# A two-layer transformer block with two expert stages: expert steps taken in pairs, the shared expert's down-projection split around them, and the combine moved into the same block

## The chip, the cores and the metric

One core of a Trainium2 chip runs the whole program. The metric is the device time of one execution in microseconds (us), median of three runs. Five engines work side by side: PE (matrix multiply), DVE (VectorE), ACT (ScalarE), POOL (GpSimd) and SP (it issues DMAs here). Everything is float32 unless said otherwise.

## The reference, cut to what matters

The input is `x` of 4 x 256 tokens of 256 numbers. Four layers add to it: a latent attention, an expert layer, a rotary attention, and the same expert layer again. Only the expert layer is touched by the change, and it runs twice ("first" and "second" stage below):

```
gu = x @ se_gate_up_w.T
shared = silu(gu[:, :704]) * gu[:, 704:] @ se_down_w.T
shared = shared * sigmoid(x @ shared_gate_w.T)
probs = softmax(x @ gate_w.T)                    # 60 experts
weights, sel = top_k(probs, 4)
for each expert e:                               # I = 176
    gu_e = x @ w13[e].T
    h = silu(gu_e[:, :I]) * gu_e[:, I:]
    acc += cw[:, e] * (h @ w2[e].T)
x = x + shared + acc                             # x here is normalised first
```

## The kernel before, in words

The four layers are "phases" of `build`; `experts` (L890) writes an expert layer. It has three blocks; a block ends with a barrier of all engines, and each engine drains its work before it.

**The routing block** (L1035 to L1264). The logits, the four best experts of each token and the tables of the tiles are computed. The 4096 (token, expert) pairs are sorted by expert into tiles of `SLOT` = 32 rows; four tiles make a step, and there are `STEPS` = 47 steps, enough for the worst case. For this input the tiles fill a little over 39 steps in the first stage and exactly 39 in the second (157 and 156 tiles, counted from the reference); the last steps, to number 46, hold nothing and are computed all the same. In the same block the up-projection of the shared expert runs in 12 "units" (`shared_up(n)` on PE, L1082; SiLU and a copy on ACT, L1154 and L1155; the product on POOL, `shared_h(n)`, L1050). Units 0 to 8 (`EARLY` = 9) come ahead of the "listing": eight groups of matmuls (L1134) that turn 0/1 tables (`in_row`, `in_step` from DVE, L1253 and L1255; `with_value` from POOL, L1067) into `ids` (which token row goes to which slot), `dest` and `wts`. Units 9 to 11 follow it. When `ids` is there, POOL issues the first four gathers (`gather`, L956) of normalised rows, and then makes the last three products. When the table of experts is there (`row_ready`), SP starts the loads of the first 16 experts' weights.

**The steps block** (L1286 to L1500). Weights lie in a ring of `RING` = 16 experts (`w13`, `w2`), 544 KB for an expert. SP issues the load of expert r (`load_expert`, L940) when the last step that used expert r - 16 is through (`down_done`), and behind it waits for the landing of expert r - 4 (`confirm_expert`, L951; `w_ready` tells the others), so at most five are in flight. A step k does this:

- POOL gathers 128 rows (`xg`, 4 buffers), issued when step k - 4 has been turned;
- PE turns them (`turn_x`, two transposes, L1329), DVE copies them out (`copy_x`, L1464);
- PE multiplies with gate and up (`gate_up`, L1342 and L1347): each of the four tiles sits in its own 32 columns of the array, so four matmuls of four experts run side by side. A step reads up to four experts; lane 0 reads the ring itself, the other three read copies made by DVE (`near_up`, `near_down`, two lanes, L1473 and L1482) and ACT (`far_up`, `far_down`, one lane, L1409 and L1417), three deep;
- ACT takes SiLU of the gate half (`silu`, L1425), DVE multiplies it with the up half and the weights `wts` (`gate`, L1490);
- PE turns the result (`turn_h`, L1358), ACT copies it (`copy_h`, L1431), PE multiplies with down (`down`, L1370 and L1375), ACT copies the result (`copy_y`, L1439, 3 buffers `y`), POOL scatters it to memory (`scatter`, L1305).

The order on each engine is written out by hand. PE's is `turn_x(k+1)`, `gate_up(k)`, `turn_h(k-1)`, `down(k-2)` (L1383 to L1391). ACT's is `silu(k)`, `copy_h(k-1)`, `far_down(k)`, `copy_y(k-2)`, `far_up(k+2)`. DVE's is `copy_x(k+1)`, `near_up(k+1)`, `gate(k)`, `near_down(k)`. POOL ends with a wait for all scatters (L1317).

**The combine block** (L1511 to L1554). SP loads for each of 8 tiles t of 128 tokens the four rows of each token (`yk`, 512 KB, 4 buffers, L1518). PE does the shared expert's down-projection, `bank[t] = shT @ se_down` (L1533, 96 matmul records for the 8 tiles). DVE folds four rows to one (L1543, L1545), adds it to `x` (L1547), adds the shared part (L1550) and, in the first stage, takes the statistics of the next norm (L149). The second stage stores `x` (L1524).

## Time and profile before

| | us |
|---|---|
| median of 3 runs | 956.14 (955.3 to 960.78) |
| the profiled execution | 958.45 |
| its span in the trace | 956.7 |

The span is the time between the first and the last instruction in the trace; the profiled execution's own time is 1.75 us more. Of the span PE is busy 88%, DVE 59%, ACT 44%, POOL 43%. The steps of the first stage run from 330 to 490 us, its combine from 499 to 523; those of the second from 760 to 920, its combine from 929 to the end. "PEclk" or the granted clock is the share of full speed (1.00 is 2.4 GHz, 0.50 is 1.2 GHz) that TensorE was given. A DMA share of 1 means that the core's 16 DMA engines were busy all the time. A bracket at the end of a row of the timeline, [1.18 <-SPq L954], says how long the engine sat idle before the row and what ended that.

### The profile page before, as it was taken

Reading aid. Unit: us, or ns where it says so; the run is one execution under the profiler, and the core shown is the slowest. Engines: PE = TensorE matmul, PEld = TensorE weight load, DVE = VectorE, ACT = ScalarE, POOL = GpSimd, SP = SyncE. Lnnn points to the kernel's source line nnn. Section 1 sums busy time; section 2 is a strip of 40 time slices with the busy share of each in tenths; the row PEclk is TensorE's granted clock in tenths of the full one; section 3 lists DMA queues with packets and bytes.
Section 4 is the critical chain, followed back from the end, with each engine's and each line's share of the span. In section 5 each row is a group of like instructions: output and inputs, shape, how many; then the busy total and the mean of one; then the engine's idle time right before and its main releaser. Section 6 shows DMA issues by size and latency. Waiting matters only on the chain. (4 is left out here: it accounts for less than half of the span.)

```text
span 956.7 us, 22482 instructions
## 1 busy us (share of the span) xinstructions
PE 839.0 (88%) x6384; PEld 493.1 (52%) x6384; DVE 566.5 (59%) x1450; ACT 423.8 (44%) x1178; POOL 415.6 (43%) x437
## 2 busy tenths in 40 slices
PE   4889999999699799989948799999699799988948
PEld 4556566666545433333326577777545434333327
DVE  3355455545276177766728576776386177766726
ACT  2354444444122177656720455455222176665720
POOL 1032132323126557766621365565226457766620
PEclk9999999999789799999979899999789799999979
DMA  8400000000106859999014000000107869999015
GB/s 314 185 2 1 0 0 0 0 1 1 45 1 189 207 177 301 298 303 261 31 35 143 1 1 1 0 0 1 45 1 187 215 179 304 293 292 266 30 36 185
DMA packets 49091, 108.32 MB, mean 113 GB/s; under 512 B 9741, under 2 KB 14795, under 8 KB 48481
## 3 DMA queue, kind: packets, MB, share of 16 engines
q1 hardware_dynamic: 39968, 90.31, 31.5%
q0 software_dynamic: 9024, 16.82, 6.2%
q8 instruction: 47, 0.77, 0.3%
q14 instruction: 52, 0.42, 0.1%
HBM read 99.47 MB, written 15.47 MB: 120 GB/s over the span
## 5 line engine op out<-in xcount | busy, mean ns | idle before, releaser
L692 POOL TENSOR_TENSOR prob<-prob,rinv 128x512 f32<-128x512 f32 (+1 forms) x128 | 105.3, 826 | 188.7 <-DVE rinv L836 188.2
L1342 PE MATMUL bank<-w,xgT 128*32 x376 | 133.2, 478 | 21.0 <-issue 9.8
L1473 DVE COPY lane<-w 128x704 f32 x188 | 93.1, 535 | 90.6 <-PE bank L1347 46.6
L1305 POOL DMA_INDIRECT y_rows<-y,dest x94 | 112.6, 1198 | 55.0 <-ACT y L1439 31.1
L1347 PE MATMUL bank<-lane,xgT 128*32 128x352 f32 x1128 | 134.6, 478 | 0.0
L958 POOL DMA_INDIRECT xg<-xn_rows,ids x94 | 98.3, 1045 | 71.8 <-ACT y L1439 24.9
L632 ACT ACTIVATE prob<-S,nmax 128x128 f32<-128x128 f32 (+1 forms) x256 | 104.9, 418 | 53.0 <-DVE nmax L830 52.3
L461 PE MATMUL S<-kT,qT 128*128 (+2 forms) x512 | 119.9, 344 | 6.1 <-ACT qT L611 4.5
L1409 ACT ACTIVATE lane<-w 128x704 f32 x94 | 74.2, 791 | 65.6 <-SPq L954 45.3
L1375 PE MATMUL bank<-lane,hTs 96*32 96x256 f32 x1128 | 99.6, 385 | 0.0
L1370 PE MATMUL bank<-w,hTs 96*32 x376 | 98.4, 385 | 0.0
L845 DVE COPY probT<-T 128x512 f32<-128x512 f32 (+1 forms) x128 | 70.3, 550 | 46.9 <-PE T L481 46.6
L1090 PE MATMUL bank<-xnT,w_se_up 128*128 128x512 f32 x192 | 90.7, 631 | 0.0
L830 DVE TENSOR_REDUCE nmax<-S 128x2 f32<-128x512 f32 (+1 forms) x128 | 71.1, 555 | 32.1 <-PE S L462 31.0
L461 PEld LDWEIGHTS S<-kT,qT 128*128 128x128 f32 x512 | 77.2, 191 | 16.9 <-issue 4.1
L1482 DVE COPY lane<-w 96x512 f32 x188 | 77.5, 451 | 0.0
L1342 PEld LDWEIGHTS bank<-w,xgT 128*32 128x32 f32 x376 | 34.4, 111 | 72.1 <-issue 72.1
L481 PE MATMUL T<-ident,prob 128*128 128x128 f32 x384 | 64.5, 278 | 5.9 <-POOL prob L692 3.2
L1533 PE MATMUL bank<-w_se_down,shT 128*128 128x256 f32 x192 | 46.3, 407 | 23.7 <-PEq L1286 23.7
L1053 POOL TENSOR_TENSOR shT<-sg,up 128x512 f32<-128x512 f32 x24 | 31.6, 1315 | 80.2 <-ACT up L1155 80.1
L1090 PEld LDWEIGHTS bank<-xnT,w_se_up 128*128 128x128 f32 x192 | 38.6, 205 | 46.4 <-issue 46.0
L481 PEld LDWEIGHTS T<-ident,prob 128*128 128x128 f32 x384 | 43.7, 141 | 33.0 <-issue 22.8
(183 smaller groups left out, 1479.4 us busy)
## 6 DMA issues: line engine op xcount, KB each, us to landing
w<-w_dram SPq DMA_DIRECT2D x120, 352.0 KB
w<-w_dram SPq DMA_DIRECT2D x120, 192.0 KB
yk<-y_rows SPq DMA_DIRECT2D x16, 512.0 KB, 4.8
w_wq_nopeT<-wq_nopeT_dram SPq DMA_DIRECT2D x1, 2048.0 KB, 9.2
w_wo_a<-wo_a_dram SPq DMA_DIRECT2D x1, 2048.0 KB, 15.7
xn_rows<-xn SPq DMA_DIRECT2D x2, 1024.0 KB, 4.4
w_se_up<-se_up_dram SPq DMA_DIRECT2D x1, 1536.0 KB, 19.0
xg<-xn_rows,ids POOLq DMA_INDIRECT x94
```

What stands on the lines that cost most here:

```text
L461: pe.matmul(to, qT[:, i, h, :], k_slice(b, i, h // 8), start=True, stop=True)
L481: last = pe.transpose(T[use.bank][:, at:at + P], prob[:, p % 4, j, kb * P:(kb + 1) * P], g["ident"][:, :])
L632: last = act.activation(prob[:, p % 4, j, 0:w], S[p % 4][:, j * 256:j * 256 + w], ACT.Exp, bias=nmax[:, i, h:h + 1], scale=1.0, accum_out= ...
L692: pool.tensor_tensor(prob[:, p % 4, :, 0:w], prob[:, p % 4, :, 0:w], rinv[:, i, 2 * p:2 * p + 2].unsqueeze(2).broadcast_to([P, 2, w]), ALU ...
L958: pool.indirect_dma_start(xg[:, k % STEP_DEPTH, :], None, g["xn_dram"], bass.IndirectOffsetOnAxis(ap=ids[:, k:k + 1].bitcast(U32), axis=0) ...
L1090: last = pe.matmul(bank[up_bank(n) + s][:, :], g["se_up"][:, c, col:col + P], g["xnT"][:, c, half * 512:(half + 1) * 512], start=(c == 0), ...
L1305: pool.indirect_dma_start(g["y_dram"], bass.IndirectOffsetOnAxis(ap=dest[:, k:k + 1].bitcast(U32), axis=0), y[:, k % YD, :], None, bounds_ ...
L1342: pe.matmul(G[k % 2][0:SLOT, 0:2 * INTER], xgT[:, k % 2, c, 0:SLOT], w13[:, bass.ds(at[k], 1), c, :].rearrange("p a n -> p (a n)"), start= ...
L1347: last = pe.matmul(G[k % 2][rows, 0:2 * INTER], xgT[:, k % 2, c, rows], lane13[:, k % LANE_DEPTH, lane - 1, c, :], start=(c == 0), stop=(c ...
L1370: pe.matmul(Y[k % 2][0:SLOT, 0:D], hT[:, k % 2, c, 0:SLOT], w2[:, bass.ds(at[k], 1), c, :].rearrange("p a n -> p (a n)"), start=(c == 0), ...
L1375: last = pe.matmul(Y[k % 2][rows, 0:D], hT[:, k % 2, c, rows], lane2[:, k % LANE_DEPTH, lane - 1, c, :], start=(c == 0), stop=(c == 1), ti ...
L1473: last = dve.tensor_copy(lane13[:, k % LANE_DEPTH, n, :, :], w13[:, bass.ds(e, 1), :, :].rearrange("p a c n -> p (a c) n"))
```

## The change

1. **Pairs.** Steps go in pairs p of 2p and 2p + 1 (24 pairs, the last of one step). `turn_x`, `copy_x`, `silu`, `gate`, `turn_h`, `copy_h` work on both steps at once. PE turns x of the next pair and h of the last one, and then runs `gate_up` and `down` in turns. The weights `wts` are applied in `copy_y` in place of `gate`.
2. **Buffers and POOL.** 6 buffers for gathered rows in place of 4 (so 6 gathers in the routing block), 4 for `y` in place of 3. POOL's loop goes in pairs.
3. **Routing block.** DVE makes `with_value` itself, in one instruction for each t; units 7, 8 and 9 of the shared up-projection go between the groups of the listing, and 10 and 11 behind it.
4. **Shared down.** Tiles 0 and 1 at the start of the steps block (and DVE adds them to `x` there), 2 and 3 behind the last pair, 4 behind the last turn, 5 to 7 behind the last `down`.
5. **Combine in the steps block.** SP itself waits for the scatters and then issues all 8 loads of `yk`, which now lie in the ring's memory. DVE takes the tiles two by two. There is no block and no barrier between steps and combine.

Two tables of numbers and the layout of PSUM follow from this. The core of the diff:

```diff
-STEP_DEPTH = 4
-Y_DEPTH = 3
+PAIRED = -(-STEPS // 2)
+STEP_DEPTH = 6
+Y_DEPTH = 4
-EARLY = 9
+EARLY = 7
...
@@ routing block, POOL @@
-                    for n in range(ALONE):
-                        shared_h(n)
-                    for t in range(NT):
-                        if ALONE + t < EARLY:
-                            shared_h(ALONE + t)
-
-                        pool.wait_ge(in_step_ready, t + 1)
...
-                        for v in range(2):
-                            last = pool.tensor_tensor(with_value[:, at, v], in_step[:, at],
...
+                    for n in range(UNITS - 2):
+                        shared_h(n)
                     pool.wait_ge(ids_ready, 1)
...
                     for k in range(STEP_DEPTH):
                         gather(pool, k)
-                    for n in range(EARLY, UNITS):
+                    for n in range(UNITS - 2, UNITS):
                         shared_h(n)
@@ routing block, PE @@
                     for t in range(NT):
+                        if t in (2, 4, 6):
+                            shared_up(EARLY + t // 2 - 1)
                         pe.wait_ge(value_ready, t + 1)
...
@@ routing block, DVE, for each t @@
+                        own(dve.tensor_tensor(in_step[:, t % LIST_DEPTH], iota[:, 0:STEPS].unsqueeze(1).broadcast_to([P, K, STEPS]),
...
+                        dve.tensor_tensor(with_value[:, t % LIST_DEPTH],
+                                          in_step[:, t % LIST_DEPTH].unsqueeze(1).broadcast_to([P, 2, K, STEPS]),
+                                          value[:, t].unsqueeze(3).broadcast_to([P, 2, K, STEPS]),
+                                          ALU.mult).then_inc(value_ready, 1)
@@ steps block, SP, behind the last confirm_expert @@
+                    for j in range(YD):
+                        sp.wait_ge(y_stored[j], 16 * (earlier(j, YD) + uses(j, YD)))
+                    for t in range(NT):
+                        sp.dma_start(yk[:, t], rows[t]).then_inc(y_loaded[t], 16)
@@ steps block, POOL @@
+                    for p in range(PAIRED + 2):
+                        if p >= 2:
+                            for k in steps_of(p - 2):
+                                scatter(k)
+                        for k in (2 * p + XD, 2 * p + XD + 1):
+                            if k < STEPS:
+                                pool.wait_ge(x_turned, pairs_before + (k - XD) // 2 + 1)
+                                gather(pool, k)
@@ steps block, PE @@
                     turn_x(0)
+                    pe.wait_ge(loaded["se_down"], 16 * len(LATE))
+                    pe.wait_ge(sh_done, 2 * SHARED_CHUNKS)
+                    for t in range(FIRST_SHARED):
+                        shared_down(t)
+                    for p in range(PAIRED):
+                        find_experts(p)
+                        if p + 1 < PAIRED:
+                            turn_x(p + 1)
+                        if p >= 1:
+                            turn_h(p - 1)
+                        for k in (2 * p, 2 * p + 1):
+                            if k < STEPS:
+                                gate_up(k)
+                            if k == 2:
+                                pe.wait_ge(summed, FIRST_SHARED)
+                            if k >= 2:
+                                down(k - 2)
+                    pe.wait_ge(h_done, pairs_before + PAIRED - 1)
+                    for t in range(FIRST_SHARED, FIRST_SHARED + 2):
+                        shared_down(t)
+                    turn_h(PAIRED - 1)
+                    for t in range(FIRST_SHARED + 2, FIRST_SHARED + 3):
+                        shared_down(t)
+                    down(STEPS - 1)
+                    for t in range(FIRST_SHARED + 3, NT):
+                        shared_down(t)
@@ steps block, ACT @@
                     far_up(0)
+                    for p in range(PAIRED + 1):
+                        if p >= 1:
+                            copy_h(p - 1)
+                        if 2 * p + 1 < STEPS:
+                            far_up(2 * p + 1)
+                        if 2 * p < STEPS:
+                            far_down(2 * p)
+                        if p >= 1:
+                            copy_y(2 * p - 2)
+                        if 2 * p + 2 < STEPS:
+                            far_up(2 * p + 2)
+                        if p < PAIRED:
+                            silu(p)
+                        if 2 * p + 1 < STEPS:
+                            far_down(2 * p + 1)
+                        if 1 <= 2 * p - 1 < STEPS:
+                            copy_y(2 * p - 1)
@@ steps block, DVE @@
+                    copy_x(0)
                     near_up(0)
+                    for t in range(FIRST_SHARED):
+                        add_shared(t)
+                    for p in range(PAIRED):
+                        if p + 1 < PAIRED:
+                            copy_x(p + 1)
+                        if 2 * p + 1 < STEPS:
+                            near_up(2 * p + 1)
+                        near_down(2 * p)
+                        if 2 * p + 2 < STEPS:
+                            near_up(2 * p + 2)
+                        if 2 * p + 1 < STEPS:
+                            near_down(2 * p + 1)
+                        gate(p)
+
+                    for t in range(0, NT, 2):
+                        both = (t, t + 1)
...
+                        if t >= FIRST_SHARED:
+                            for u in both:
+                                add_shared(u)
```

How the instructions move, word for word. First PE in the middle of the steps: `ident,xg` are the turns of x, `ident,h` those of h, `w,xgT` and `lane,xgT` are gate/up, `w,hTs` and `lane,hTs` are down. Before, one step:

```order
L1329 MATMUL bank<-ident,xg 128x128 [waits xgT_done,x_gathered1]
L1329 MATMUL bank<-ident,xg 128x128
...
L1342 MATMUL bank<-w,xgT 32x352
L1347 MATMUL bank<-lane,xgT 32x352 x3
...
L1358 MATMUL bank<-ident,h 96x128 [waits hT_done,h_done]
L1358 MATMUL bank<-ident,h 96x128
L1370 ISA [waits hT_done,far2,near2]
L1370 MATMUL bank<-w,hTs 32x256
L1375 MATMUL bank<-lane,hTs 32x256 x3
```

Now, one pair:

```order
L1366 MATMUL banks<-ident,xg 128x128 [waits xgT_done,x_gathered1,x_gathered0]
L1366 MATMUL banks<-ident,xg 128x128 x3
L1402 MATMUL banks<-ident,h 96x128 [waits hT_done,h_done]
L1402 MATMUL banks<-ident,h 96x128 x3
L1384 REGISTER_ALU [waits near13,far13,h_done,xgT_done]
...
L1389 MATMUL banks<-lane,xgT 32x352 x3
L1415 ISA [waits near2,far2,y_done,hT_done]
...
L1420 MATMUL banks<-lane,hTs 32x256 x3
L1384 REGISTER_ALU [waits far13,near13]
...
L1415 ISA [waits far2,near2,y_done]
```

The turns of two steps, of x and of h, now stand in one row ahead of four large groups; before, they stood between them. Next ACT in the steps (`lane<-w 128x704` is `far_up`, `96x512` is `far_down`, `act_g` is `silu`, `hTs` is `copy_h`). Before, one step:

```order
L1425 ACTIVATE act_g<-bank 128x176 [waits h_done,gu_done]
L1431 ACTIVATE hTs<-bank 96x256 [waits down_done1,h_turned]
...
L1417 ACTIVATE lane<-w 96x512
L1439 ACTIVATE y<-bank 128x256 [waits down_done1]
...
L1409 ACTIVATE lane<-w 128x704
```

Now, one pair:

```order
L1496 ACTIVATE hTs<-banks 96x512 [waits down_done1,h_turned]
...
L1472 ACTIVATE lane<-w 128x704
...
L1480 ACTIVATE lane<-w 96x512
L1504 ACTIVATE y<-banks,wts 128x256 [waits down_done1]
...
L1472 ACTIVATE lane<-w 128x704
L1489 ACTIVATE act_g<-banks 128x352 [waits h_done,gu_done]
...
L1480 ACTIVATE lane<-w 96x512
L1504 ACTIVATE y<-banks,wts 128x256 [waits down_done1]
```

The SiLU of a pair stands behind the far lane's copy for the step after the pair. Last PE at the end of the steps (`w_se_down,shT` is the shared down-projection). Now:

```order
L1352 MATMUL banks<-w_se_down,shT 128x256 [waits h_done]
L1352 MATMUL banks<-w_se_down,shT 128x256 x11
L1402 MATMUL banks<-ident,h 96x128 [waits hT_done,h_done]
L1402 MATMUL banks<-ident,h 96x128
L1352 MATMUL banks<-w_se_down,shT 128x256 x6
L1415 ISA [waits near2,far2,y_done,hT_done]
```

Before, only a barrier stood between the last down and all 48:

```order
L1375 MATMUL bank<-lane,hTs 32x256 x3
L1286 UNCONDITIONAL_BRANCH
L1527 UNCONDITIONAL_BRANCH [waits barrier_Pool_Activation_PE_DVE_SP_release]
L1533 MATMUL bank<-w_se_down,shT 128x256 [waits sh_done3,loaded_late]
L1533 MATMUL bank<-w_se_down,shT 128x256 x47
```

Three tiles' worth of shared matmuls now come between the last gate/up and the last down.

## Rows read from the trace of the kernel before

**Rows 1.** Stretches: time, busy PE, PEld, DVE, ACT, POOL; clock, DMA share, GB/s
```profile
360.00:452.00 92.00, 86.37 (x1000) 33.91 (x1000) 65.81 (x165) 60.39 (x139) 63.09 (x57) 0.98 1.03 297
456.50:487.00 30.50, 30.17 (x374) 12.15 (x372) 22.38 (x56) 23.24 (x51) 16.36 (x16) 1.00 0.07 21
```

**Rows 2.** SP's own waits, 270 to 500 us: total, times, longest
```profile
SPq L954 <- DMA w<-w_dram: 26.3, 28, 2.6
```

**Rows 3.** Timeline of the first routing block's end: start, duration, engine, operation
```profile
288.96 14.00 PE L1090 MATMUL bank<-xnT,w_se_up 128*128 128x512 f32 x32
...
302.80 2.81 PE L1134 MATMUL bank<-with_value,in_row 128*128 128x94 f32 x24
...
317.92 1.28 POOL L958 DMA_INDIRECT xg<-xn_rows,ids  x1 [4.42 <-DVE ids L1262]
...
328.62 1.26 POOL L1053 TENSOR_TENSOR shT<-sg,up 128x512 f32<-128x512 f32 x1 [2.17 <-ACT up L1155]
...
330.58 0.63 PE L1329 MATMUL bank<-ident,xg 128*128 128x128 f32 x4 [3.16 <-PEq L1035]
```

**Rows 4.** SP's first ring load in the steps, from its timeline
```profile
343.36 0.34 SPq L948 DMA_DIRECT2D w<-w_dram  x1
```

**Rows 5.** Timeline of one undisturbed step late in the first stage
```profile
475.88 0.44 PE L1329 MATMUL bank<-ident,xg 128*128 128x128 f32 x2
476.02 0.38 ACT L1439 ACTIVATE y<-bank 128x256 f32<-128x256 f32 x1
...
476.25 0.48 PE L1342 MATMUL bank<-w,xgT 128*32 x1
...
476.79 0.79 ACT L1409 ACTIVATE lane<-w 128x704 f32 x1 [0.39 <-issue]
...
477.57 0.42 PE L1358 MATMUL bank<-ident,h 128*96 128x128 f32 x2
477.71 0.32 ACT L1425 ACTIVATE act_g<-bank 128x176 f32<-128x176 f32 x1
...
477.93 0.40 PE L1370 MATMUL bank<-w,hTs 96*32 x1
...
478.93 0.44 PE L1329 MATMUL bank<-ident,xg 128*128 128x128 f32 x2
```

**Rows 6.** Timeline: ACT's last wait for a weight, and the last steps
```profile
456.57 0.79 ACT L1409 ACTIVATE lane<-w 128x704 f32 x1 [1.18 <-SPq L954]
...
482.37 0.48 PE L1342 MATMUL bank<-w,xgT 128*32 x1 [0.33 <-DVE h L1490]
...
484.17 0.40 DVE L1490 SCALAR_TENSOR_TENSOR h<-bank,wts,act_g 128x176 f32<-128x176 f32 x1 [1.21 <-ACT act_g L1425]
...
488.98 0.98 POOL L1305 DMA_INDIRECT y_rows<-y,dest  x1 [0.30 <-issue]
```

**Rows 7.** POOL's drain at the end of the steps block: ns min/median/max, first, last start
```profile
L1286 POOLq DRAIN  x2: 7404/7408/7411, 491.3 to 921.8; - x2
```

**Rows 8.** Timeline of the first combine
```profile
498.96 12.66 SPq L1518 DMA_DIRECT2D yk<-y_rows  x8
499.16 22.40 PE L1533 MATMUL bank<-w_se_down,shT 128*128 128x256 f32 x96 [11.82 <-PEq L1286]
502.21 0.69 DVE L1543 TENSOR_TENSOR yk<-yk 128x512 f32<-128x512 f32 x1 [16.97 <-DMA yk<-y_rows]
...
504.37 0.43 DVE L149 BATCH_NORM_STATS2 ln_stats<-x 128x6 f32<-128x256 f32 x1
504.71 0.67 DVE L1543 TENSOR_TENSOR yk<-yk 128x512 f32<-128x512 f32 x1
...
522.19 0.43 DVE L149 BATCH_NORM_STATS2 ln_stats<-x 128x6 f32<-128x256 f32 x1
```

**Rows 9.** Timeline of the second combine: the loads, the last addition
```profile
929.41 13.61 SPq L1518 DMA_DIRECT2D yk<-y_rows  x8
...
953.62 0.48 DVE L1550 SCALAR_TENSOR_TENSOR x<-bank,small,x 128x256 f32<-128x256 f32 x1 [0.59 <-PE bank L1533]
```

More of the change, by code:

```diff
@@ L974, in experts @@
             g["xn"] = sb("xn", [P, NT, D])
+            g["xnT"] = sb("xnT", [P, DC, TOK])
             sg = sb("sg", [P, 2, 512])
@@ L1137, in _ @@
                         last.then_inc(listed, 1)
-                    for n in range(EARLY, UNITS):
+                    for n in range(UNITS - 2, UNITS):
                         shared_up(n)
@@ new lines, in turn_x @@
+                    def turn_x(p):
+                        for k in steps_of(p):
+                            pe.wait_ge(x_gathered[k % XD], 16 * (k // XD + 1 + earlier(k % XD, XD)))
+                        if p >= 1:
+                            pe.wait_ge(xgT_done, pairs_before + p)
+                        for s, k in enumerate(steps_of(p)):
+                            for c in range(DC):
+                                col = (s * DC + c) * P
+                                last = pe.transpose(TX[:, col:col + P], xg[:, k % XD, c * P:(c + 1) * P], g["ident"][:, :])
```

261 lines of the change are left out of this document (110 added, 151 removed).

## The prediction

> **What bounds the kernel now.** I read the stretches first, then the waits of SP's queue, then the timelines at three places: where the steps begin, one undisturbed step, and the way from the last gate/up into the combine.
>
> The stretch from 360 to 452 us of the first stage has a DMA share of 1.03 at 297 GB/s while PE is busy for 86.4 of 92 us; from 456.5 to 487 the DMAs are nearly idle (0.07) and PE is busy for 30.2 of 30.5 [rows 1]. So the stage has two parts. In the first, weights come no faster than the DMA engines bring them. SP's waits say the same: 28 waits for a weight to land, 26.3 us [rows 2]. A step uses 60/39.25 = 1.53 experts of 544 KB and gathers and scatters 256 KB, together about 1.1 MB, which at 297 GB/s takes 3.7 us, and PE needs 3.05 us for a step (475.88 to 478.93, [rows 5]). The ring, filled ahead, hides this for some 25 steps and then runs dry; PE's missing 5.6 us in [rows 1] are that. The last weight lands close to 456.5 us: ACT waited 1.2 us for it, and not again [rows 6]. Only the steps behind it, 38 to 46, are at PE's pace. The reader is to see that busy 88% doesn't mean that a faster PE order is worth 12% of anything: for 110 us of a stage it mostly reaches the DMA sooner.
>
> From the last gate/up (482.37, [rows 6]) to the loads of the combine (498.96, [rows 8]) 16.6 us pass: down and copies to about 488, the last scatter, issued until 489.96 [rows 6], its landing until about 491.3, and then POOL's drain of 7.41 us at the block's end [rows 7]. The combine takes 23.7 us in the first stage (498.96 to 522.62, [rows 8]) and 24.7 in the second (929.41 to 954.10, [rows 9]), where DVE waits for PE's shared matmuls at the end.
>
> **The change part by part**, times of the first stage, the profiled execution.
>
> *Routing block.* Before, units 5 to 8 end and the listing begins at 302.8; two units earlier is 288.96 + 2 x 3.46 = 295.9 (14.00 us for 32 matmul records is 3.46 for a unit with its tail, [rows 3]). The listing's 64 records at 2.81/24 = 0.117 us are 7.5 us, the three units between them 10.4: ids about 314.7 if DVE keeps up, gathers from about 315.3, where they begin at 317.9 now [rows 3]. DVE does in_step, in_row and with_value for each t; I take 1.9 us for the three, so DVE is 15 us from 293 on and just keeps ahead. POOL then issues six gathers (1.3 us each) in place of four, and the last two products (1.26 each, [rows 3]): done at about 325.7, the block over at about 326.2 in place of 330.6. Bounds: 324.5, if POOL is not held up; 329.5, if DVE is late by a unit. I take a gain of 4.4 us there.
>
> *Start of the steps.* What follows gives it back. PE turns x (0.7 us), then 24 shared matmul records. They cost 22.40/96 = 0.233 us each in the combine [rows 8], 5.6 us; the row includes a cold start, and if all of it ran at 1.2 GHz it would be twice that. I take 7. DVE stands behind them, in order: it adds both tiles (1 us), then copies x and the near lanes for step 1 before gate/up of step 1 can run. Counted on: gate/up 0 at 334.9, gate/up 1 at about 337, h turned at 340, gate/up 2, down 0 over at 343.4. The first ring load is at 343.36 now [rows 4]. So the DMA-bound part begins where it did, +-2 us, and ends where it did: the bytes are the same. The pairs free slots two at a time and a little faster, for which I give 0.3 us.
>
> *The pair on PE.* In the undisturbed step gate/up takes 1.32 us to the next turn, the turn of h 0.36, down 1.00, the turn of x 0.32 to 0.37 [rows 5]. A pair had four short turns, 6.1 us in all. Now eight transposes at about 0.12 follow each other and two of four changes of shape go. If a change costs about 0.12 each way, PE alone needs 5.4 to 5.6 us for a pair. But the closed chain is near that. From the start of gate/up to the SiLU are 1.46 us (476.25 to 477.71, [rows 5]); the SiLU of a pair 0.47 (0.32 for 176 columns), the gating 0.57 (0.40 for 176, [rows 6]), and PE must turn h behind it. In ACT's order the SiLU stands behind the far copy of the next pair, which itself starts 0.77 us after the copy of y (476.02 to 476.79, [rows 5]); that puts the SiLU 0.3 us later than PE's result. So a pair takes 5.7 us; ends 5.4 (PE alone) and 6.1 (as two steps now). DVE's and ACT's own work is 4.9 and 4.7 us a pair, under this. Of POOL, four indirect DMAs at 1.0 to 1.3 us with 0.3 between them are 5.3 us, under it too.
>
> *Behind the last weight.* Gate/up 38 can start some 2.8 us after it: far copy, SiLU and gate of the pair before, turn. Then four pairs, 22.8 us, to gate/up 46: 25.6 us, against 482.37 - 456.5 = 25.9 with the rounding of landing to copy now; I book 0.5 us. In the second stage gate/up 46 starts 1.4 us later after the last weight; 1.9 us.
>
> *To the combine.* From gate/up 46: gate/up 1.3, two downs 1.8, shared tiles 2 and 3 5.2, turn 0.35, shared tile 4 2.7, down 46 with its tail 1.2, copy 0.5, scatter 1.8, landing 1.3: 16.2 us, and SP goes on at once. Now it is 16.6. The drain leaves the path (7.4 us) and 7.9 us of shared matmuls come on to it, since they stand ahead of the last down. Gain 0.3.
>
> *The combine.* PE is off it, and all eight loads are issued at once. DVE's part: a tile takes 2.50 us now (502.21 to 504.71, [rows 8]). Two of eight additions of 0.5 us are gone. Taken in pairs, an operation needs the one before its neighbour, not the one just before: the fold that nothing holds starts 0.34 us after the start of a statistic of 0.43 us (504.37, 504.71, [rows 8]), so about 0.13 us a link is saved, 0.4 for a tile. That makes 16 us with statistics, 13.5 without, behind a first landing of 3.2 us (502.21 - 498.96, [rows 8]). The loads bind too: 4.19 MB at 297 GB/s [rows 1] are 14.1 us, and the last pair takes 4 us behind them. I take 20 us (bounds 18 and 22.5) and 19 (17 and 22). Gains 3.7 and 5.7.
>
> The Trainium skill speaks against the pairing of additions: "VectorE: DVE Perf Modes", section "The DRAIN you can't avoid", says that a pipeline flush follows each operation and that leaving out semaphores between a chain of copies saved nothing. By it a tile would keep 2.4 us, the combine 22 in place of 20, and the whole 3 to 4 us less gain. The two rows above, 0.34 us behind a start of 0.43, do not agree with it in full, so I keep my figure.
>
> *Sum.* First stage 0.3 + 0.5 + 0.3 + 3.7 = 4.8; second 0.3 + 1.9 + 0.3 + 5.7 = 8.2; together 13.0 us off a span of 956.7. What lies around the span (1.75 us) stays. The profiled execution is 2.3 us above the median; I take the 13.0 from the median: 943.1.
>
> **The rivals.**
>
> *A: PE's pace sets the whole stage.* If the DMA bound is soft, the pair's gain counts 23 times. Gate/up 46 would come at 334.9 + 23 x 5.7 = 466.0, not at 482.4: 16.4 us a stage, with 0.3 and the combine's 9.4 some 43 us: 913. For it: PE is busy 86.4 of 92 us even there. Against it: share 1.03, 28 waits of SP [rows 1, 2]. Half of it can come in if the start is earlier than I count.
>
> *B: the give-back is larger.* The steps begin 2 us later than now (cold shared matmuls, DVE behind them), and the combine is bound by its loads at 22 us: first stage -2 + 0.5 + 0.3 + 1.7, second -2 + 1.9 + 0.3 + 2.7, together 3.4: 952.7. For it: eight loads of 512 KB at once have no row.
>
> *C: the pair's closed chain is slower than two steps.* SiLU waits for a far copy that waits for a weight, gate for SiLU, the turn for gate, and nothing of PE's is left to fill it. It decides above (482.4 - 334.9)/23 = 6.4 us for a pair, when PE's pace, no longer the DMA, ends the stage. At 6.9 us gate/up 46 is at 493.6, 11.2 us late per stage; with the gain of the ends (4.0 and 6.0) the time is 956.1 + 22.4 - 10.0 = 968.5. For it: the chain is at PE's own length by my count, and both engines wait in order. Against: it must be 1.2 us longer than counted.
>
> *D: the drain stays on the path.* If SP's wait for the scatters ends only with POOL's drain, 7.4 us a stage come back and the time is 943.1 + 14.8 = 957.9. Against it: the wait ends on semaphores of the landing, and the drain begins at 491.3, behind POOL's own wait for them [rows 7].
>
> **How the numbers follow.** Forecast 0.62; A 0.07; B 0.19; C 0.09; D 0.03. This measurement tells about 1% from no change, that is 9.6 us. The forecast's own range is 937 to 950 (start +-2 us a stage, pair 5.4 to 6.1 over eight pairs, combine bounds); about 0.08 of its 0.62 lies within 1%. Faster: 0.54 + 0.07 = 0.61; same: 0.08 + 0.19 + 0.03 = 0.30, less what D and B spill, 0.29; slower 0.10. The range leaves out most of A and C: 936 to 955.
>
> **What would show it.** In the trace after: the gathers begin near 315 and the steps near 326; the first ring load is within 2 us of 343.4; in the stretch from 360 to 450 the DMA share is 1.0 and PE is idle more than before (each pair it gains 0.4 us and waits it away again); the last wait of ACT for a weight near 456; undisturbed pairs of 5.7 us; the loads of `yk` issued about 16 us behind gate/up 46, with POOL's drain beside them; the combine 20 us. A first ring load after 346, pairs over 6.4 us, or SP waiting for POOL's drain would make the prediction wrong, and so would a last weight well ahead of 450.

## The result and the profile after

| | us |
|---|---|
| the kernel before, median of 20 runs | 958.26 (952.44 to 963.99) |
| the changed kernel, median of 20 runs | 950.29 (947.45 to 955.33) |
| ratio of the two | 0.9924, 95% interval 0.9904 to 0.9944 |
| span of the profiled execution, before and after | 956.7 and 945.6 |

The change gains some 7.3 us (5.4 to 9.2), where 13.0 were forecast, and 950.29 lies just above the forecast's range of 937 to 950. The forecast's 943.1 was counted from a median of 956.14 (3 runs); with 20 runs that median is 958.26, so 2.1 of the 7.2 us between 943.1 and 950.3 are the base and not the change. The two profiled executions are 11.1 us apart; 8.3 of these lie in the two expert stages. The rest lies between the stages (200.5 us before, 196.8 after), in a stretch that was not changed and that takes 196.7 to 200.6 us in the kernels of this case.

A stage is best cut at five places. The clock starts at the first weight load of the routing block (293.6 us before, [rows 3] and [rows 4] are on the same axis; 294.5 after), because nothing of this layer ahead of it was changed. All columns are differences of two starts in the timeline; the combine runs from its first load to the end of the last VectorE row. First and second stage are given as a/b, in us, each figure rounded by itself. The forecast of the second stage is the kernel before less the gains that the prediction gives it.

| kernel | to the first turn | to gate/up 0 | to gate/up 46 | to the combine's loads | combine | sum |
|---|---|---|---|---|---|---|
| before | 37.0/37.3 | 3.8/3.6 | 148.0/148.9 | 16.6/16.6 | 23.7/24.7 | 229.0/231.0 |
| forecast | 32.6/32.9 | 8.7/8.5 | 146.7/146.1 | 16.2/16.3 | 20/19 | 224.2/222.8 |
| changed | 36.7/36.9 | 8.4/8.8 | 145.0/145.7 | 15.8/16.8 | 19.7/18.0 | 225.6/226.1 |

Four of the five columns came within 0.5 us of the forecast or better. The first did not: the routing block gave 0.3 and 0.4 us in place of 4.4.

**Where the steps begin.** The timeline of the changed kernel, first stage, answers [rows 3] and [rows 4] (start, duration, engine, operation, idle time before it and what ended it):

```profile
316.74 1.27 POOL L957 DMA_INDIRECT xg<-xn_rows,ids  x1 [0.95 <-DVE ids L1252]
...
323.54 1.00 POOL L957 DMA_INDIRECT xg<-xn_rows,ids  x1 [0.30 <-issue]
324.56 2.48 POOL L1052 TENSOR_TENSOR shT<-sg,up 128x512 f32<-128x512 f32 x2
331.00 0.42 POOL L1326 MEMSET h<- 128x384 f32 x1 [3.95 <-POOLq L1034]
...
331.19 1.09 PE L1366 MATMUL banks<-ident,xg 128*128 128x128 f32 x4 [9.21 <-PEq L1034]
332.07 7.17 PE L1352 MATMUL banks<-w_se_down,shT 128*128 128x256 f32 x24
...
339.60 0.48 PE L1384 MATMUL banks<-w,xgT 128*32 x1
...
348.26 0.34 SPq L947 DMA_DIRECT2D w<-w_dram  x1
```

POOL's last product is done at 327.0, yet the next block starts 4 us later, and the row says who held it: POOL's queue, at the block's end (L1034). The view of that line, and of the end of the steps block (ns min/median/max, first and last start):

```profile
L1034 POOLq DRAIN  x2: 7591/7605/7619, 323.1 to 745.7; - x2
...
L1300 POOLq DRAIN  x2: 8446/8447/8448, 498.0 to 921.6; - x2
```

The first ends at 330.7. The last gather is over at 324.54, 6.2 us ahead of that; e1 and e9 below show that the block's end follows the gathers and not the product. The first ring load follows 17.1 us behind the first turn, where the forecast had 17.2 (326.2 to 343.4).

**The part bound by the loads.** Stretches (busy PE, PEld, DVE, ACT, POOL; clock, DMA share, GB/s), and SP's waits from 340 to 505 us (total, times, longest), which answer [rows 1] and [rows 2]:

```profile
364.00:452.00 88.00, 77.66 (x960) 37.32 (x952) 60.27 (x134) 58.79 (x107) 59.94 (x54) 0.96 1.04 302
458.00:487.00 29.00, 27.55 (x374) 13.31 (x366) 20.76 (x49) 21.76 (x41) 16.39 (x15) 1.00 0.08 25
```

```profile
SPq L953 <- DMA w<-w_dram: 24.3, 28, 2.0
SPq L947 <- PE banks L1420: 19.2, 6, 15.6
```

DMA share 1.04 with 28 waits for a landing: the same picture as before, with PE less busy (77.7 of 88 us). From the first to the last of the 44 loads it is 101.7 us, before 103.7.

**One undisturbed pair**, against [rows 5]:

```profile
466.06 0.66 PE L1366 MATMUL banks<-ident,xg 128*128 128x128 f32 x4
...
466.96 0.64 PE L1402 MATMUL banks<-ident,h 128*96 128x128 f32 x4 [0.24 <-DVE h L1563]
467.53 0.48 PE L1384 MATMUL banks<-w,xgT 128*32 x1
...
471.76 0.66 PE L1366 MATMUL banks<-ident,xg 128*128 128x128 f32 x4
```

5.70 us from turn to turn, as forecast, and the 0.24 us of PE waiting for the gated rows shows that the closed chain is what holds it.

**The end of the steps and the combine**, against [rows 6], [rows 8] and [rows 9]:

```profile
484.62 0.48 PE L1384 MATMUL banks<-w,xgT 128*32 x1
...
487.67 5.45 PE L1352 MATMUL banks<-w_se_down,shT 128*128 128x256 f32 x24
492.96 0.38 PE L1402 MATMUL banks<-ident,h 128*96 128x128 f32 x2
493.18 2.76 PE L1352 MATMUL banks<-w_se_down,shT 128*128 128x256 f32 x12
...
498.25 0.98 POOL L1331 DMA_INDIRECT y_rows<-y,dest  x1 [7.79 <-ACT y L1504]
...
500.44 4.56 SPq L1315 DMA_DIRECT2D w<-y_rows  x8
...
512.05 1.28 DVE L1593 TENSOR_TENSOR w<-w 128x512 f32<-128x512 f32 x2
...
516.03 1.28 DVE L1593 TENSOR_TENSOR w<-w 128x512 f32<-128x512 f32 x2
...
519.35 0.76 DVE L146 BATCH_NORM_STATS2 ln_stats<-x 128x6 f32<-128x256 f32 x2
```

The drain runs on until 506.4 (498.0 + 8.4), but SP's loads go at 500.44: it left the path. In its place stand 36 shared matmuls (487.67 to 495.9) ahead of the last down, as forecast. Two tiles of the combine take 3.98 us (512.05 to 516.03) where one took 2.50 ([rows 8]).

### The profile page after: what moved, and what is told of

The parts are those of the page before. It is cut to its first block and busy times, and to the rows that moved or that the text cites. A ratio compares the mean times of both kernels' runs of the same rounds, so it can differ in the third digit from the quotient of the medians.

```text
span 945.6 us, 21898 instructions
## 1 busy us (share of the span) xinstructions
PE 803.5 (85%) x6384; PEld 496.6 (53%) x6384; DVE 557.3 (59%) x1374; ACT 420.5 (44%) x1086; POOL 393.8 (42%) x405
## 5 line engine op out<-in xcount | busy, mean ns | idle before, releaser
L1331 POOL DMA_INDIRECT y_rows<-y,dest x94 | 102.6, 1092 | 104.4 <-ACT y L1504 76.4
L1384 PE MATMUL banks<-w,xgT 128*32 x376 | 132.0, 474 | 9.3 <-DVE lane L1545 6.9
L1389 PE MATMUL banks<-lane,xgT 128*32 128x352 f32 x1128 | 133.5, 475 | 0.0
L957 POOL DMA_INDIRECT xg<-xn_rows,ids x94 | 105.0, 1117 | 42.0 <-issue 23.5
L1420 PE MATMUL banks<-lane,hTs 96*32 96x256 f32 x1128 | 100.5, 385 | 0.0
L1415 PE MATMUL banks<-w,hTs 96*32 x376 | 98.3, 385 | 0.0
L1075 PE MATMUL banks<-xnT,w_se_up 128*128 128x512 f32 x192 | 90.2, 623 | 0.0
L828 DVE TENSOR_REDUCE nmax<-S 128x2 f32<-128x512 f32 (+1 forms) x128 | 71.2, 556 | 31.9 <-PE S L460 30.8
L459 PEld LDWEIGHTS S<-kT,qT 128*128 128x128 f32 x512 | 77.3, 191 | 16.8 <-issue 4.1
L1384 PEld LDWEIGHTS banks<-w,xgT 128*32 128x32 f32 x376 | 34.6, 110 | 69.7 <-issue 69.3
L1052 POOL TENSOR_TENSOR shT<-sg,up 128x512 f32<-128x512 f32 x24 | 31.2, 1304 | 94.1 <-ACT up L1142 94.1
L1415 PEld LDWEIGHTS banks<-w,hTs 96*32 96x32 f32 x376 | 41.8, 112 | 48.3 <-issue 32.1
L1075 PEld LDWEIGHTS banks<-xnT,w_se_up 128*128 128x128 f32 x192 | 37.3, 201 | 42.6 <-issue 42.1
```

The lines of the kernel that those rows point to most:

```text
L459: pe.matmul(to, qT[:, i, h, :], k_slice(b, i, h // 8), start=True, stop=True)
L957: pool.indirect_dma_start(xg[:, k % STEP_DEPTH, :], None, g["xn_dram"], bass.IndirectOffsetOnAxis(ap=ids[:, k:k + 1].bitcast(U32), axis=0) ...
L1075: last = pe.matmul(bank[up_bank(n) + s][:, :], g["se_up"][:, c, col:col + P], g["xnT"][:, c, half * 512:(half + 1) * 512], start=(c == 0), ...
L1331: pool.indirect_dma_start(g["y_dram"], bass.IndirectOffsetOnAxis(ap=dest[:, k:k + 1].bitcast(U32), axis=0), y[:, k % YD, :], None, bounds_ ...
L1384: pe.matmul(G[p % 2][0:SLOT, s, 0:2 * INTER], xgT[:, p % 2, s, c, 0:SLOT], w13[:, bass.ds(at[k], 1), c, :].rearrange("p a n -> p (a n)"), ...
L1389: last = pe.matmul(G[p % 2][rows, s, 0:2 * INTER], xgT[:, p % 2, s, c, rows], lane13[:, k % LANE_DEPTH, lane - 1, c, :], start=(c == 0), s ...
```

## The experiments

Each ratio compares 4 to 12 runs of the kernel with runs of the kernel before that were made beside them. It is not the quotient of the medians in these tables: the two differ by up to 0.3%, so a difference "by the medians" below is good to some 3 us. The columns are those of the table above:

| kernel | time, us | ratio to before, 95% | first turn | gate/up 0 | gate/up 46 | loads | combine |
|---|---|---|---|---|---|---|---|
| e1 two early gathers | 938.8 | 0.9786 (0.9750 to 0.9823) | 31.8/31.6 | 9.1/7.7 | 146.1/145.1 | 15.8/16.5 | 20.2/17.8 |
| e2 no shared down ahead | 945.8 | 0.9869 (0.9833 to 0.9905) | 36.4/36.9 | 4.2/4.0 | 147.0/145.9 | 15.8/15.8 | 20.3/18.3 |
| e3 last down first | 937.5 | 0.9765 (0.9722 to 0.9807) | 36.7/36.4 | 8.3/8.7 | 145.0/147.5 | 9.0/9.0 | 19.8/18.1 |
| e4 all three | 926.8 | 0.9648 (0.9600 to 0.9696) | 31.9/31.8 | 7.6/6.8 | 148.2/148.8 | 9.0/9.0 | 20.2/19.0 |
| e5 = e1 and e3 | 922.7 | 0.9639 (0.9605 to 0.9674) | 31.2/31.4 | 7.7/7.6 | 146.5/145.7 | 9.0/9.0 | 19.4/17.4 |
| e6 = e4, four gathers | 925.6 | 0.9637 (0.9608 to 0.9666) | 34.3/34.2 | 4.2/4.0 | 147.8/145.0 | 9.0/9.0 | 20.2/19.0 |
| e7 fewer bytes, changed | 926.9 | 0.9679 (0.9649 to 0.9709) | 36.8/37.0 | 9.0/8.3 | 133.6/134.5 | 15.8/16.3 | 19.4/17.5 |
| e8 fewer bytes, before | 939.4 | 0.9795 (0.9766 to 0.9825) | 37.0/37.7 | 3.8/3.6 | 140.3/140.9 | 16.6/16.6 | 24.2/23.8 |
| e9 = e3, no early gather | 938.0 | 0.9776 (0.9730 to 0.9823) | 37.7/38.2 | 7.8/7.8 | 147.7/144.8 | 9.0/9.0 | 19.9/17.9 |
| e10 combine's own block | 962.3 | 1.0036 (1.0012 to 1.0060) | 36.8/36.2 | 8.3/7.6 | 145.0/147.1 | 22.1/22.1 | 19.7/17.8 |
| e11 tile by tile | 955.3 | 0.9965 (0.9941 to 0.9989) | 37.1/37.3 | 8.8/8.2 | 147.9/144.8 | 15.8/16.4 | 21.9/18.7 |
| e12 old routing block | 953.6 | 0.9950 (0.9923 to 0.9977) | 38.4/37.4 | 7.9/7.8 | 147.1/146.1 | 15.8/16.8 | 19.7/18.0 |

The column of gate/up 46 varies by 3 us between kernels whose steps are the same (changed, e1, e3, e5, e10, e11, e12: 144.8 to 147.9, mean 146.0 of fourteen stages), so a single difference of that size in it says nothing. The first turn varies by 1.1 us between kernels whose routing blocks are the same (changed, e2, e3, e7, e10, e11: 36.2 to 37.3). The other columns repeat within 0.6 us in most cases.

### Two early gathers

```diff
 # routing block, POOL
-for k in range(STEP_DEPTH):
+for k in range(2):
     gather(pool, k)
 # steps block, POOL, behind the memset of h
+for k in range(2, STEP_DEPTH):
+    gather(pool, k)
```

> The changed kernel, with two of the six early gathers left in the routing block and the other four issued first thing in the steps block. Theory A (the routing block ends when POOL's drain ends, some 6 to 7 us after the last indirect DMA was issued, whatever else is done): the drain behind the second gather ends by about 326, the steps start at 326 to 327 in place of 331.2, the first ring load comes near 344 in place of 348.3. How much of these 4.6 us reaches the end is open: in the changed kernel a first load that was 4.9 us late left gate/up 46 only 2.2 us late. If the stretch from first to last load is bound by the loads, all of it arrives: 4 to 4.6 us a stage, 9 us in all, about 941. If the loads only fill up a slack (theory B), it is 1 to 2 us a stage, 947 to 948. Theory C (the block's end waits for the shared products on PE, ACT and POOL, not for the gathers): the steps start within 1 us of 331, time unchanged near 950.

Timeline of POOL and the view of the block's end:

```profile
318.06 1.00 POOL L957 DMA_INDIRECT xg<-xn_rows,ids  x1 [0.31 <-issue]
...
322.91 1.26 POOL L1052 TENSOR_TENSOR shT<-sg,up 128x512 f32<-128x512 f32 x1 [2.16 <-ACT up L1142]
325.92 0.42 POOL L1326 MEMSET h<- 128x384 f32 x1 [1.75 <-POOLq L1034]
```

```profile
L1034 POOLq DRAIN  x2: 2292/2548/2803, 322.9 to 746.1; - x2
```

The last gather ends at 319.06, the drain at 325.7, 6.6 us later (6.3 in the second stage), and the steps start 4.8 and 5.3 us sooner. Theory A, and all of it arrives: 11.5 us by the medians, for 10.1 us of start. PE's and ACT's work there is the same, and POOL's last product moved by 2.6 and 2.4 us only, so neither set the block's end. In every kernel here that reloads whole experts the first ring load comes 8.2 to 9.6 us behind gate/up 0, and the last load 34 to 37 us ahead of gate/up 46, so there is no slack in which a later start could hide. Theories B and C are out.

### No shared down ahead of the steps

```diff
-FIRST_SHARED = 2
+FIRST_SHARED = 0
```

> The changed kernel without shared down ahead of the steps (all eight tiles behind gate/up 46, two tiles ahead of turn h, one ahead of down 46, five behind it). Removes 7.2 us of PE ahead of gate/up 0, which the trace has at 339.6: it should start near 334 (the gather, turn and copies allow no less), the first ring load near 343 in place of 348.3. Behind the last weight nothing on the path changes, two more tiles stand beside the loads of the combine, and VectorE has two more adds there (about 1 us a stage). Theory A (loads bound the stretch, an earlier start arrives whole): 4 to 5 us less a stage, 1 us back, 942 to 944. Theory B (an earlier start is mostly waited off again): 1 to 2 us less a stage and 1 us back, 948 to 950. Theory D (shared down warmed TensorE's clock, and without it the first gate/ups run at the lower granted clock): no gain or a loss, 950 or more.

Gate/up 0 stands 4.4 and 4.7 us sooner, the gain is 4.5 us in all by the medians (5.3 by the ratios), and 945.8 is 1.8 us above the 942 to 944 of theory A. The stretch of the first two gate/ups shows what theory D was about, first in this kernel, then in the changed one (the clock is the third number from the end):

```profile
334.00:337.50 3.50, 3.45 (x24) 1.20 (x28) 3.16 (x8) 0.00 (x0) 2.42 (x3) 0.50 0.23 67
```

```profile
331.20:335.00 3.80, 3.80 (x11) 3.20 (x12) 1.55 (x3) 2.72 (x4) 1.86 (x3) 0.50 0.07 16
335.00:339.50 4.50, 4.50 (x22) 3.82 (x20) 0.33 (x2) 0.00 (x0) 0.54 (x1) 0.92 0.13 39
339.50:345.00 5.50, 3.51 (x38) 1.27 (x36) 4.89 (x12) 0.98 (x2) 2.32 (x2) 1.00 0.14 40
```

After the idle end of the block the granted clock is 0.50, which is 1.2 GHz. Without the shared tiles the first gate/ups run at it (0.79 us a matmul, later 0.46); in the changed kernel the shared tiles pass through it, and gate/up 0 has 1.00. But the low clock costs no time up to the loads: the first ring load comes 8.6 us behind gate/up 0 here and 8.7 in the changed kernel, in both stages. There gate/up 1 waits for VectorE, which first adds the two shared tiles:

```profile
342.43 0.48 PE L1384 MATMUL banks<-w,xgT 128*32 x1 [1.43 <-DVE lane L1545]
```

Without the additions that wait is gone, and the slower matmuls take its place. Of the start's 9.1 us the two additions in the combine take 0.6 and 0.3 us back, and the third column is longer by 2.0 and 0.2, which lies within its scatter. Theory D's clock is there, its loss is not; where the rest of the 9.1 us went is not settled.

### Last down ahead of the shared tiles

```diff
-for t in range(FIRST_SHARED, FIRST_SHARED + 2):
-    shared_down(t)
 turn_h(PAIRED - 1)
-for t in range(FIRST_SHARED + 2, FIRST_SHARED + 3):
-    shared_down(t)
 down(STEPS - 1)
-for t in range(FIRST_SHARED + 3, NT):
+for t in range(FIRST_SHARED, NT):
     shared_down(t)
```

> The changed kernel with turn h and down of step 46 directly behind down 45, and shared down of tiles 2 to 7 behind both. In the changed kernel turn h of the last step stands at 492.96, down 46 at 495.86 and the last scatter at 498.25, because 36 shared matmuls (8.2 us) are ahead of it in PE's order. Theory A (PE's order sets the tail): turn h at 488.5 to 489.5 (it needs gate/up 46, SiLU and the gate), the last scatter near 492, the loads of the combine 6 to 6.5 us earlier; shared down then ends about 500.5, beside the loads and the first folds, so the adds of tiles 2 and 3 wait little: 5 to 6 us less a stage, 938.5 to 940. Theory E (the combine then waits for shared down, since its loads come early): the gain is halved, 2.5 to 3 us a stage, 944 to 945. Theory F (the scatters' own completion or another wait holds the loads): no change, 950.

9.0 us to the loads in place of 15.8 and 16.8, and the combine is as long as it was: the shared tiles fit beside the scatter and the loads. 12.8 us by the medians, theory A and slightly more than it gave.

### All three

> The three edits together: two early gathers, no shared down ahead of the steps, down 46 ahead of all shared tiles. If the gain of an earlier start arrives whole (theory A of the first two), start 9 us earlier a stage and tail 5 us: 28 us less, 922 to 925, unless the pair's own pace (5.7 us by PE) then takes over as the bound; with an earlier start mostly waited off (theory B) 3 us and 5 us a stage, 934 to 936; with eight shared tiles behind down 46 (11 us) holding up the adds of the combine, 2 us a stage more, 938 to 940.

926.8, between the 922 to 925 of a gain that arrives whole and the 934 to 936 of theory B. The start is no sum of its parts, and the second turn of x shows why:

```profile
332.64 1.09 PE L1368 MATMUL banks<-ident,xg 128*128 128x128 f32 x4 [5.52 <-DMA xg<-xn_rows,ids]
```

It stands ahead of gate/up 0 and waits 5.5 us for gathers 2 and 3, which are now late. The shared tiles would have cost nothing in that gap.

### Two early gathers and the last down first

> Two early gathers and down 46 ahead of tiles 2 to 7, shared down of tiles 0 and 1 kept ahead of the steps. By the runs so far (e1: 938.8, gate/up 46 to the combine's loads 16 us; e3: 9.0 us there) the two gains are in different places and add: 938.8 - 2 x 6.9 = 925. If the shared tiles ahead of the steps are hidden behind the four late gathers (theory G: the second turn of x, which stands ahead of gate/up 0 on PE, waits for gathers 2 and 3), this equals the kernel with all three edits (926.8) within 3 us. If they cost their 7 us there, it is 5 us or more above it.

922.7, 36 us under the kernel before, and the fastest median of all, though by their ratios e4, e5 and e6 can't be told apart. With the shared tiles kept, gate/up 0 follows the first turn in 7.7 and 7.6 us, against 7.6 and 6.8 without them: they are hidden behind the late gathers. Gate/up 0 also has a granted clock of 1.00 here (333 to 337 us) and of 0.50 in e4. Theory G; by the medians this kernel is 4.1 us below e4, a little more than the 3 us that G allowed.

### Four early gathers, all shared tiles behind

> As the kernel with all three edits, but with four early gathers (two pairs' rows) and two late ones. Theory G (late gathers 2 and 3 hold PE's second turn of x): POOL's drain ends 6.4 us behind the fourth gather, at 327.5 in place of 326, but gate/up 0 follows the first turn in 4.3 us in place of 7.7, so it stands at 331.8 in place of 333.7, and with the same 146 us from there to gate/up 46 the time is 2 to 4 us less a kernel: 922 to 925. Theory H (only the block's start counts): 1.5 us later a stage, 930.

First turn at 34.3 and 34.2, gate/up 0 at 38.6 and 38.2 us behind the first weight load: 0.9 and 0.4 us sooner than with two gathers and no shared tiles (e4), less than the 1.9 expected. 925.6 is just outside of the 922 to 925 that theory G gave; H's 930 is further off.

### Fewer weight bytes, in both kernels

```diff
-sp.dma_start(w2[:, j, :, :], ...).then_inc(w_loaded[j], 16)
+if r < RING:
+    sp.dma_start(w2[:, j, :, :], ...).then_inc(w_loaded[j], 16)
```

with `landed` counting 16 less for each entry that is loaded again. These two kernels leave out the loads of `w2` for experts 16 to 59, so those steps multiply with other experts' down weights.

> The changed kernel without the loads of w2 for experts 16 to 59 (the entries keep the w2 of the first sixteen): 44 loads of 192 KB less in each stage, 35% of the bytes of the stretch in which the ring is reloaded, every wait and step as they are. Theory A (that stretch, 101.7 us from the first to the last load, is held by the bytes): the steps fall back to PE's own pace of 5.7 us a pair, the stretch is 98 us or less, and gate/up 0 to gate/up 46 takes 132 to 137 us in place of 145: 8 to 13 us a stage, 924 to 934. Theory J (the stretch is held by the entries' release, thus by the steps): no change, 950.

> The same omission in the kernel before (no w2 for experts 16 to 59). Its undisturbed step is 3.05 us (6.1 for two), its stretch from first to last load 103.7 us, where 44 experts are 34.5 steps, which is 105 us at that pace. Theory A with the step close behind: gate/up 0 to gate/up 46 goes from 148 to 140 or 142 us, 6 to 8 us a stage, 942 to 946; so the two kernels then differ by 14 to 20 us where they differ by 8 with all bytes. Theory J: no change, 957. If bytes hide nothing of the pairs' gain, the two kernels with fewer bytes differ by the same 8 us.

SP's waits from 340 to 425 us, first of the changed kernel, then of the one before; no other wait is left in either, so none for a weight to land:

```profile
SPq L947 <- PE banks L1421: 41.3, 20, 16.2
```

```profile
SPq L948 <- PE bank L1376: 40.1, 25, 11.2
```

Gate/up 0 to 46 falls from 145.0 and 145.7 to 133.6 and 134.5 in the changed kernel, and from 148.0 and 148.9 to 140.3 and 140.9 in the one before. The loads, and not only the steps' own pace, set this stretch in both, and theory J is out. So the pairs are worth 6.7 and 6.3 us a stage when no load holds them (5.8 against 6.1 us for two steps), and 3.0 and 3.1 with all bytes (2.4 if the mean of 146.0 is taken for the changed kernel): the loads hide half or more of what the pairs give. The kernels differ by 12.4 us here, less than the 14 I had as lower end, but more than the 8 with all bytes; 939.4 for the one before is 2.6 us under the 942 that I expected at least.

### No early gather

> Down 46 ahead of the shared tiles, and no gather at all in the routing block: all six first thing in the steps block. It stands beside the kernel with two early gathers (922.7). Theory A (the drain at the block's end waits 6 to 7 us behind the last indirect DMA): with none outstanding POOL's drain takes under 1 us, the block ends by 325, right behind the last shared product on POOL at 324. The rows then come late: two gathers from 325.5 and their landing, the first turn at 330 to 332 in place of 325.3, gate/up 0 near 338 to 339 in place of 333, so 5 to 6 us a stage more, 933 to 935. Rival (the drain is as long without a gather, because it belongs to the products): the drain stays at 2 us or more and the block ends at 326 or later, 936 or more.

```profile
322.68 1.26 POOL L1052 TENSOR_TENSOR shT<-sg,up 128x512 f32<-128x512 f32 x1 [2.08 <-ACT up L1142]
324.25 0.42 POOL L1326 MEMSET h<- 128x384 f32 x1 [0.31 <-POOLq L1034]
325.11 1.27 POOL L957 DMA_INDIRECT xg<-xn_rows,ids  x1 [0.45 <-issue]
326.69 1.00 POOL L957 DMA_INDIRECT xg<-xn_rows,ids  x1 [0.31 <-issue]
```

Without an indirect DMA in the block, POOL goes on 0.31 us behind its last product: the long drain belongs to the gathers. The rows then come late:

```profile
331.77 0.66 PE L1368 MATMUL banks<-ident,xg 128*128 128x128 f32 x2 [10.29 <-DMA xg<-xn_rows,ids]
```

That is 4.1 us behind the second gather's end. Gate/up 0 is 6.6 and 7.1 us later than in e5, and the whole 15.3 us by the medians. The time, 938.0, is above the 933 to 935 that theory A gave and in the range of its rival (936 or more), but not by the rival's reason: the block ended at 324.0 and not at 326 or later.

### The combine in a block of its own

```diff
+with nc.Block() as block:   # SP's loads and VectorE's combine, unchanged
```

> The changed kernel with the combine (SP's loads, VectorE's adds) in a block of its own again, all else as changed. Theory (the barrier's price is POOL's drain behind the last scatter): the last scatter is issued at 498.25 to 499.23, the drain ends 6.5 to 7.3 us behind it at 506.5, the loads start at 506.8 in place of 500.4, and all of it is on the path: 6.4 us a stage in stage 1, 5.5 to 6 in stage 2, 962 to 963, slower than the kernel before by some 4. Rival (drain hidden beside the shared tiles and the loads): under 2 us a stage, 954 or less.

```profile
497.96 0.99 POOL L1321 DMA_INDIRECT y_rows<-y,dest  x1 [7.79 <-ACT y L1494]
```

```profile
506.45 3.82 SPq L1584 DMA_DIRECT2D w<-y_rows  x8
```

```profile
L1300 POOLq DRAIN  x2: 8447/8454/8462, 497.7 to 927.2; - x2
```

The loads come 22.1 us behind gate/up 46 in both stages, 6.3 and 5.3 us later, and the kernel falls behind the one before (ratio 1.0036). As expected, the barrier's price is the drain behind the last scatter, 7.2 us from that one's end at 498.95 to 506.2, and without the barrier's removal the rest of the change would not have paid.

### The combine tile by tile

```diff
-for t in range(0, NT, 2):   # each operation for tiles t and t + 1
+for t in range(NT):         # all operations of a tile, then the next tile
```

> The changed kernel with VectorE's combine one tile after the other, as in the kernel before, in place of two interleaved; loads, blocks and adds are as changed. Theory (each own result that VectorE waits for costs its way through the pipeline, which the other tile's operation covers): 5.0 us for two tiles in place of 3.98, four times, 4 us more in stage 1, and 3 to 4 in stage 2 (two tiles in 3.33 there): 957 to 958. Rival (the combine is held by the loads, which land one tile every 1.0 to 1.5 us, or shared down): under 1 us a stage, 951.

```profile
515.37 0.68 DVE L1591 TENSOR_TENSOR w<-w 128x512 f32<-128x512 f32 x1
...
517.80 0.68 DVE L1591 TENSOR_TENSOR w<-w 128x512 f32<-128x512 f32 x1
```

2.43 us a tile against 1.99 in pairs. The combine is 21.9 and 18.7 us, so pairing is worth 2.2 and 0.7. That is less than four times the 0.88 of two tiles. In pairs the first operation of tiles 1 and 3 waits for its load (0.74 and 0.31 us in the first stage), where tile by tile only tile 0 does, and tiles 0 and 1, which have no addition of a shared tile, take 3.98 us tile by tile and 4.05 as a pair. Measured is more than the rival gave and less than the theory; the 5.0 us for two tiles that I had taken from the kernel before were 4.86.

### The routing block of before

The order of before on PE, POOL and VectorE, with six gathers (the count of `in_step` goes over `ex_done`).

> The changed kernel with the routing block's order of before (with_value on POOL, nine units of shared up ahead of the lists), still six early gathers. Theory A (drain behind the last gather): the gathers start at 317.9 to 318.5, the sixth ends near 326, the steps start near 332.5 in place of 331.2: 1.2 to 1.5 us a stage more in stage 1, more in stage 2 only where the ids are later too: 953 to 954. If the new order is worth the 4.4 us a stage that the prediction gave, 959.

The first gather comes 24.1 and 24.5 us behind the first weight load, in the changed kernel 22.2 and 22.4: the new order brings `ids` some 2 us sooner. The first turn is at 38.4 and 37.4 against 36.7 and 36.9 (and 37.0 and 37.3 in the kernel before, with the old order and four gathers). So the new order is worth 1.8 and 0.5 us here, and the two additional gathers took 1.4 and 0.1 back; the second stage's figures lie within the scatter of this column. The time, 953.6, is what theory A gave, but the intervals of the two ratios overlap (0.9923 to 0.9977, 0.9904 to 0.9944). The view of the block's end in this kernel:

```profile
L1036 POOLq DRAIN  x2: 1887/2194/2502, 327.0 to 754.5; - x2
```

It ends 6.1 us behind the last gather in the first stage (329.5, 323.41), but only 4.7 us in the second (756.4, 751.66). So the drain is no fixed time behind the last gather.

## Why the prediction was wrong

Its size was wrong, by one term in each stage; no rival came in its place.

*Routing block*, the step that failed. "POOL then issues six gathers [...] in place of four, and the last two products [...]: done at about 325.7, the block over at about 326.2" counted POOL's own work and let the block end behind it. POOL was done at 327.0, but its drain ended 6.2 us behind the last gather, at 330.7, outside even the bounds of 324.5 to 329.5. In the kernel before the products came so late that they hid it: the last one is done at 329.9 [rows 3], and the drain is over 0.4 us behind that, at 330.3, when the fourth gather's end at 323.11 was already 7.2 us past:

```profile
L1035 POOLq DRAIN  x2: 1704/1707/1710, 328.6 to 758.4; - x2
```

I read the long drain for the scatters [rows 7] and did not carry it to the gathers, which are the same kind of DMA. The series e9, e1, e6, changed kernel, with 0, 2, 4 and 6 early gathers and the same routing block otherwise, shows it: POOL starts the next block 30.2, 31.7, 34.2 and 36.5 us behind the first weight load in the first stage. In the first two of these POOL's last product is done at the same time, 29.9 us, and only the gathers differ. A second, smaller miss stands in the same term: the gathers start 2.1 and 1.9 us sooner, not 2.6. Together the term gave 0.3 and 0.4 in place of 4.4: 8.1 us of the forecast's 13.0. Why the drain lasts so long is open; the runs show only what it follows. The other terms together did 3.4 us better than forecast (8.3 = 13.0 - 8.1 + 3.4), and part of that is luck: 1.7 of it lie in the third column of the first stage, within that column's scatter. Without it the miss would have been larger.

*Start of the steps.* Right in length: 17.1 us from the first turn to the first ring load against 17.2, 8.4 and 8.8 to gate/up 0 against 8.7 and 8.5. Only its start was late, so the load came at 348.26, outside of 343.4 +-2. The mark that I had set for being wrong ("a first ring load after 346") was met.

*The load-bound part.* The sum gave 0.3 for it, and the profile has 2.1 and 2.4 (first to last load 103.7 to 101.7 and 104.4 to 102.0); up to 2 us of that can be the variation of this stretch (100.6 to 104.6 in the kernels with the same steps). DMA-bound was right (e7, e8), but not as a hard wall: with a third of the bytes gone the stretch to gate/up 46 was 7.7 and 8.0 us shorter in the kernel before, and 11.4 and 11.2 in the changed one, so the loads held both, the faster steps more. The forecast also said that this part "ends where it did" whenever it begins; e1 shows the other half of that, that it begins and ends with the start of the steps, us for us.

*The pair* 5.70 us for 5.7. *Behind the last load* 0.6 and 0.4 us gained for 0.5 and 1.9; the 1.4 us that I saw in stage 2 were not there to be gained. *To the combine* 15.8 and 16.8 for 16.2. *The combine* 19.7 and 18.0 for 20 and 19.

On "VectorE: DVE Perf Modes", section "The DRAIN you can't avoid", of the Trainium skill: as the prediction read it, the pairing would save nothing and the combine be 22 us. The first combine of e11 measures 21.9 without pairing and 19.7 with it, so here the trace differs from that reading. The same section also says that a next operation which is not held starts earlier, and e11's rows agree with that: an operation that waited for the one just before it started 0.46 us behind that one's start, one that did not 0.34 to 0.35 us, at a duration of 0.42 to 0.43.

*Rivals.* A: 913 would have needed 5.8 us a pair throughout; that came only with the bytes gone (e7: 133.6 for 23 pairs). B's time of 952.7 is only 2.4 us above the measured one, but by other reasons: its combine of 22 us didn't come, and the ring's first load, 4.0 and 4.4 us late against B's 2, was late by the drain and not by cold shared matmuls, which took 7.17 us for the 7 counted. C and D did not occur (5.70 us; loads at 500.44 with the drain until 506.4).

## What to carry to other kernels

Before forecasting the end of a block, take from the trace how long POOL's drain lasts behind its last indirect DMA (mostly 6 to 7 us here), count it from that DMA as well as from POOL's last computation, and let the later of the two end the block; early gathers beyond what the next block needs at once belong behind the barrier. What the final result waits for goes ahead of work that can lie beside its DMAs: that alone was worth 12.8 us here. A part bound by loads hides half or more of what a faster step gives, but passes on what it starts late (10.1 us of start, 11.5 us of time in e1).

## What the runs showed of the hardware

POOL's drain at a block's end outlasts its last indirect DMA instruction. Behind early gathers it ended 5.7 to 6.8 us later wherever POOL's products did not end the block, whether two, four or six gathers were issued, with one exception of 4.7 us (e12, second stage). Behind the last scatter it ended 7.2 to 7.7 us later. Where no indirect DMA was in the block, 0.31 us passed (e9). It is not only a wait for the data: in the kernel before POOL first waits for the scatters to land and then still drains for 7.4 us [rows 7], 8.7 us behind the last scatter's end in all. A gather's rows were there for PE 4.1 us behind the end of its instruction (e9); by that figure the drain ended 0.6 to 2.7 us after the data, an estimate. VectorE took 1.99 us for a tile's five dependent operations when two tiles alternated, and 2.43 when they did not, with the same operations.
